# Layer-1 edge features kept three times in memory, the layer-2 feature split moved to later turns, and a standing record in the second pass

### What does this kernel compute?

```python
edge_index = jnp.stack([src, dst])
h = jnp.maximum(_layernorm(x, axis=-1), 0.0)
x = x + _L0_gnn_ref(h, edge_attr_4, edge_attr_8, L0_gnn_W1_s, ..., edge_index)
h = jnp.maximum(_layernorm(x, axis=-1), 0.0)
x = x + _L1_gnn_ref(h, node_vec1, src, dst, edge_attr_4, edge_attr_10, L1_gnn_W_si0, ...)

# layer 1 (_L0_gnn_ref), n = 50000
w = jax.nn.silu(edge_embed @ fc_w1 + fc_b1) @ fc_w2 + fc_b2      # edge_embed: 50000 x 8
xs_e, xv_e = xs[src], xv[src]
...
msg = jnp.concatenate([m0_a, m0_b, m1_a.reshape(-1, MUL0 * 3), m1_b.reshape(-1, MUL1 * 3)], axis=1)
agg = jax.ops.segment_sum(msg, dst, num_segments=n) / np.sqrt(AVG_DEG)

# layer 2 (_L1_gnn_ref)
h = jax.nn.relu(edge_length_embedded @ W_fc1 * (1.0 / np.sqrt(N_BASIS))) * RELU_GAIN   # 50000 x 10
w = h @ W_fc2 * (1.0 / np.sqrt(N_RADIAL))
```

### What does the change do?

Three things are done. (1) The layer-1 parts are stored at rows that lie three apart in a table of 72 rows. Turns 8 to 23 copy a sixteenth of the columns each, from memory to memory, into the two rows beside; from turn 28 on a load takes 72 plain rows, and earlier turns broadcast one row in three. (2) The split of the layer-2 features starts at turn 30 instead of turn 0, with one step in three turns and a third of its stores in each. (3) The table of the second pass has a record 0 of one chunk that stands there always, on padding rows; the last lane may now finish in its 41 steps like the others. With that, nine small copies of weights in the set-up move from ScalarE's queue to SyncE's.

```diff
@@ -71,6 +71,9 @@
 PRE = 8
 EVERY = 3
 SETS = 3
+COPY_AT, COPIES = 8, 16
+COPIED = COPY_AT + COPIES + 4
+SECOND_AT, SECOND_EVERY = 30, 3
 LATE = 6
 LIST_AT = EVERY * STEPS + 7
 FEATS = 2
@@ -136,12 +139,12 @@
 def build(nc, x, node_col, edge_rec, dst_rows, dst_next, row_last, dst_flat, ee, wts, out):
...
-    ee_parts = [nc.dram_tensor(f"ee_parts{k}", [PARTS ** (k + 1) * e.shape[0], EP], BF16, kind="Internal").ap() for k, e in enumerate(ee)]
+    ee_parts = [nc.dram_tensor(f"ee_parts{k}", [PARTS * PARTS * e.shape[0], EP], BF16, kind="Internal").ap() for k, e in enumerate(ee)]
...
             for g in range(PARTS):
                 sp.wait_ge(s_cast, 2 * (g + 1))
-                sp.dma_start(ee_parts[0][g * nf:(g + 1) * nf, :].rearrange("f (p r) -> p f r", p=P), e_parts[:, g * nf:(g + 1) * nf, :]).then_inc(s_parts, 16)
+                sp.dma_start(ee_parts[0][g * nf * PARTS:((g + 1) * nf - 1) * PARTS + 1:PARTS, :].rearrange("f (p r) -> p f r", p=P), e_parts[:, g * nf:(g + 1) * nf, :]).then_inc(s_parts, 16)
             lanes.store(sp, 0)
+            sp.wait_ge(s_wparts, 1)
+            for g in range(PARTS):
+                at = PARTS * PARTS * nf + g
+                sp.dma_start(fc1_parts[at:at + 1, :], w_parts[nf:nf + 1, g, :]).then_inc(s_stack, 16)
+                for j in range(PAIR):
+                    sp.dma_start(b2_parts[j * HALF + g:j * HALF + g + 1, :], b_parts[:, g, :]).then_inc(s_stack, 16)
             lanes.spread(sp, 0)
...
                 for i in range(PARTS):
                     at = i * nf * PARTS + g
                     act.dma_start(fc1_parts[at:at + (nf - 1) * PARTS + 1:PARTS, :], w_parts[0:nf, g, :]).then_inc(s_stack, 16)
-                at = PARTS * PARTS * nf + g
-                act.dma_start(fc1_parts[at:at + 1, :], w_parts[nf:nf + 1, g, :]).then_inc(s_stack, 16)
-                for j in range(PAIR):
-                    act.dma_start(b2_parts[j * HALF + g:j * HALF + g + 1, :], b_parts[:, g, :]).then_inc(s_stack, 16)
...
-            pool.memset(dflt[:, :, 0:2], 0)
+            pool.memset(dflt[:, :, 0:1], ROWS - P)
+            pool.memset(dflt[:, :, 1:2], 0)
...
+    def turn(self, n):
+
+        return divmod(n - SECOND_AT, SECOND_EVERY)
...
-    def sync(self, sp, step):
-        if 0 <= step < self.n:
+    def sync(self, sp, n):
+        step, g = self.turn(n)
+        if 0 <= step < self.n and g == 0:
             c = step
             sp.wait_ge(self.s_ee, 16 * (c + 1))
             if c >= STAGES:
@@ -504,21 +515,23 @@
         if 0 <= step - STAGES < self.n:
             c = step - STAGES
             sp.wait_ge(self.s_cast, self.casts(c, PARTS - 1))
-            sp.wait_ge(self.s_parts, self.parts0 + 16 * PARTS * PARTS * c)
-            for g in range(PARTS):
-                for i in range(PARTS):
-                    at = (i * PARTS + g) * self.nf + c * FEATS
-                    to = self.parts_out[at:at + FEATS, :].rearrange("f (p r) -> p f r", p=P)
-                    sp.dma_start(to, self.part[:, c % STAGES, g, :, :]).then_inc(self.s_parts, 16)
+            if g == 0:
+                sp.wait_ge(self.s_parts, self.parts0 + 16 * PARTS * PARTS * c)
+            for i in range(PARTS):
+                at = (i * PARTS + g) * self.nf + c * FEATS
+                to = self.parts_out[at:at + FEATS, :].rearrange("f (p r) -> p f r", p=P)
+                sp.dma_start(to, self.part[:, c % STAGES, g, :, :]).then_inc(self.s_parts, 16)
         if step == STAGES + self.n:
             sp.wait_ge(self.s_wparts, 2)
-            for g in range(PARTS):
-                for i in range(PARTS):
-                    at = (g * PARTS + i) * self.nf
-                    sp.dma_start(self.fc1[at:at + self.nf, :], self.w_parts[:, g, :]).then_inc(self.s_parts, 16)
-
-    def scalar(self, act, step):
-
+            for i in range(PARTS):
+                at = (g * PARTS + i) * self.nf
+                sp.dma_start(self.fc1[at:at + self.nf, :], self.w_parts[:, g, :]).then_inc(self.s_parts, 16)
+
+    def scalar(self, act, n):
+
+        step, sub = self.turn(n)
+        if sub:
+            return
         for g in range(PARTS):
             c = step - 1 - g
             if 0 <= c < self.n:
@@ -530,8 +543,11 @@
                     act.wait_ge(self.s_rest, self.rests(c, g - 1))
                 act.copy(self.part[:, c % STAGES, g, :, :], self.e[:, c % STAGES, :, :]).then_inc(self.s_cast, 1)
 
-    def vector(self, dve, step):
-
+    def vector(self, dve, n):
+
+        step, sub = self.turn(n)
+        if sub:
+            return
         for g in range(PARTS - 1):
             c = step - 1 - g
             if 0 <= c < self.n:
...
@@ -687,13 +700,13 @@
         self.link(dve, dve.tensor_tensor(done[:, :], self.plan_all[:, STEPS, 0:LANES], self.start[:, :], ALU.subtract))
         self.link(dve, dve.tensor_scalar(done[:, :], done[:, :], 1.0 / GRID, 0.5 / GRID - 0.5, ALU.mult, ALU.add))
         self.link(dve, dve.tensor_scalar(done[:, :], done[:, :], ROUND, -ROUND, ALU.add, ALU.add))
-        self.link(dve, dve.scalar_tensor_tensor(out=done[:, :], in0=done[:, :], scalar=self.ok[:, 0:1], in1=self.cap[:, :], op0=ALU.mult, op1=ALU.min))
+        self.link(dve, dve.tensor_scalar(done[:, :], done[:, :], self.ok[:, 0:1], float(PER_LANE), ALU.mult, ALU.min))
 
         self.link(dve, dve.tensor_scalar(left[:, :], done[:, :], -1.0, float(PER_LANE), ALU.mult, ALU.add))
         self.link(dve, dve.tensor_tensor(prod[:, :, :], self.mask[:, :, :], left[:, :].unsqueeze(1).to_broadcast(wide), ALU.mult))
         self.link(dve, dve.reduce_sum(first[:, :], prod[:, :, :], AX.X))
         self.link(dve, dve.tensor_tensor(left[:, :], first[:, :], left[:, :], ALU.add))
-        dve.tensor_copy(self.tot_i[:, :], left[:, LANES - 1:LANES])
+        dve.tensor_scalar(self.tot_i[:, :], left[:, LANES - 1:LANES], 1.0, None, ALU.add)
         self.link(dve, dve.tensor_tensor(first[:, :], first[:, :], done[:, :], ALU.subtract))
 
         eq = prod[:, 0:TC, :]
@@ -709,7 +722,7 @@
         dve.tensor_tensor(pos[:, :], pos[:, :], rec[:, :, 3], ALU.add)
         self.link(dve, dve.tensor_tensor(flag[:, :], rec[:, :, 3], flag[:, :], ALU.is_ge))
 
-        self.link(dve, dve.tensor_scalar(pos[:, :], pos[:, :], -2.0 * LISTED, None, ALU.add))
+        self.link(dve, dve.tensor_scalar(pos[:, :], pos[:, :], 1.0 - 2.0 * LISTED, None, ALU.add))
         self.link(dve, dve.tensor_tensor(pos[:, :], pos[:, :], flag[:, :], ALU.mult))
         self.link(dve, dve.tensor_scalar(pos[:, :], pos[:, :], 2.0 * LISTED, None, ALU.add))
         dve.tensor_scalar(flag[:, :], self.bound[:, 0:TC], N - 0.5, 2.0 * LISTED, ALU.is_gt, ALU.mult)
...
@@ -779,7 +792,7 @@
     deep = 1 if first else 2
     edge_rec, long_tab, ee, regs = v["edge_rec"], v["long_tab"], v["ee_parts"][layer], v["regs"]
     nrow = ee.shape[0]
-    krad = PARTS * nrow + PARTS if first else nrow
+    krad = nrow + PARTS if first else nrow
     fc1 = v["fc1_parts" if first else "fc1_parts1"]
     second_features = v["second_features"]
     hidden = 64 if first else 100
...
@@ -906,15 +920,22 @@
         def _(sp):
             edges_at, *nodes_at, late = (regs[k * LANES:(k + 1) * LANES] for k in range(SETS + 2))
 
+            thrice = ee.rearrange("(q r) e -> q r e", r=PARTS)
+
+            def copy_features(k):
+
+                cols = slice(k * (EP // COPIES), (k + 1) * (EP // COPIES))
+                sp.dma_start(thrice[:, 1:PARTS, cols], thrice[:, 0:1, cols].to_broadcast([nrow // PARTS, PARTS - 1, EP // COPIES])
+                             ).then_inc(s_copies, 16)
+
             def load_tile(t, j, start):
 
                 if first or t.serial:
                     sp.dma_start(win[:, t.place, j, :], edge_rec[bass.ds(start, P), :]).then_inc(win_in[t.slot], 16)
                 rows = ee[:, bass.ds(start, P)]
-                to = ee_sb[0:PARTS * nrow if first else nrow, t.slot, j, :]
-                if first:
-                    rows = rows.unsqueeze(1).to_broadcast([nrow, PARTS, P])
-                sp.dma_start(to, rows).then_inc(win_in[t.slot], 16)
+                if first and not t.serial and t.n < COPIED:
+                    rows = thrice[:, 0:1, bass.ds(start, P)].to_broadcast([nrow // PARTS, PARTS, P])
+                sp.dma_start(ee_sb[0:nrow, t.slot, j, :], rows).then_inc(win_in[t.slot], 16)
 
             def node_of(t, j):
                 return sp.snap(nodes_at[t.at % SETS][t.lane + j], min_val=0, max_val=N)
@@ -963,6 +984,8 @@
                                     sp.reg_mov(late[k - LATE], nodes_at[t.at % SETS][k])
                         sp.load(nodes_at[t.at % SETS] + edges_at, plan_all[0:1, t.at, :])
                     load_waits(t)
+                    if first and t.n == COPIED:
+                        sp.wait_ge(s_copies, 16 * COPIES)
                     for j in range(PAIR):
                         load_tile(t, j, sp.snap(edges_at[t.lane + j], min_val=0, max_val=EP - P))
                     if first:
@@ -975,6 +998,8 @@
```

(2 more changed lines are left out.)

### What did one profiled run look like?

One profiled execution on the slowest core, in us unless ns is written; L12 is line 12 of the kernel. 1 busy time (PEld: TensorE's weight loads), 2 busy tenths in 40 slices (PEclk: granted clock), 3 DMA queues, 4 the chain that ended last, 5 costly groups with the idle time before them and its releaser, 6 DMA issues. The chain is left out here.

```text
span 2362.3 us, 79413 instructions
## 1 busy us (share of the span) xinstructions
PE 2163.6 (92%) x22034; PEld 2043.5 (87%) x22035; DVE 1914.4 (81%) x8668; ACT 1924.7 (81%) x5178; POOL 1555.4 (66%) x1928
## 2 busy tenths in 40 slices
PE   0679999999999999999999999938999999999995
PEld 0569889889999998899999999828999999999995
DVE  5759888889889888888898989616888888888884
ACT  2658888878888888889899999717999999999994
POOL 4658887777787788777777777306655555555550
PEclk9989999999999999999999999858999999999997
DMA  5755544444454455445444445207887787887781
GB/s 154 169 147 128 128 128 122 130 116 127 126 128 124 132 132 126 117 126 133 133 133 131 130 130 134 90 26 186 206 203 203 197 209 198 205 206 201 203 202 53
DMA packets 498576, 346.78 MB, mean 147 GB/s; under 512 B 188441, under 2 KB 484523, under 8 KB 498139
## 3 DMA queue, kind: packets, MB, share of 16 engines
q1 hardware_dynamic: 400380, 204.91, 34.3%
q0 software_dynamic: 41568, 69.58, 13.4%
q10 hardware_dynamic: 56192, 67.22, 8.2%
HBM read 194.48 MB, written 146.95 MB: 145 GB/s over the span
## 5 line engine op out<-in xcount | busy, mean ns | idle before, releaser
L1035 POOL DMA_INDIRECT xg<-table,from_row x412 | 417.1, 1012 | 339.0 <-DVE msg L1208 205.4
L1597 PE MATMUL out_ps<-w_out,aggT 128*128 128x128 f32 (+1 forms) x4932 | 603.2, 272 | 39.0 <-issue 23.4
L1597 PEld LDWEIGHTS out_ps<-w_out,aggT 128*128 128x128 f32 x4932 | 587.5, 193 | 46.5 <-issue 30.0
L1035 POOL DMA_INDIRECT xg<-in_x,win x412 | 471.7, 1145 | 168.1 <-issue 117.2
L1582 PE MATMUL agg_ps<-sel,msg 128*128 128x128 f32 x3720 | 525.5, 283 | 15.0 <-DVE msg L1208 12.0
L1582 PEld LDWEIGHTS agg_ps<-sel,msg 128*128 128x128 f32 x3720 | 465.1, 195 | 18.3 <-DVE msg L1208 16.5
L1413 ACT ACTIVATE msg<-pw,win 128x64 f32<-128x64 f32 x1236 | 346.7, 364 | 8.4 <-DVE pw L1189 8.4
L1424 ACT COPY aggT<-agg_ps 128x768 f32<-128x768 f32 (+1 forms) x310 | 248.2, 801 | 35.0 <-PE agg_ps L1582 9.5
L1048 POOL TENSOR_TENSOR rs<-ve,neghalf 128x4 f32<-128x4 f32 x207 | 237.6, 1148 | 17.2
L1458 ACT ACTIVATE kept<-out_ps,a_sb 128x320 f32<-128x320 f32 x410 | 193.6, 523 | 50.1 <-PE out_ps L1626 39.3
L1379 ACT ACTIVATE hn<-xn,nmr,rs 128x192 f32<-128x192 f32 x412 | 201.6, 539 | 35.8 <-DVE nmr L1140 35.2
(11 more groups left out here) (195 smaller groups left out, 4973.6 us busy)
## 6 DMA issues: line engine op xcount, KB each, us to landing
base_tab<-kept ACTq DMA_DIRECT2D x205, 320.0 KB
kept<-base_tab SPq DMA_DIRECT2D x205, 320.0 KB
xn<-in_x SPq DMA_DIRECT2D x412, 80.5 KB, 1.9
table<-kept SPq DMA_DIRECT2D x410, 80.0 KB
out<-kept SPq DMA_DIRECT2D x410, 80.0 KB
ee_sb<-ee_parts SPq DMA_DIRECT2D x412, 22.5 KB, 1.7
ee_parts<-part SPq DMA_DIRECT2D x45, 196.0 KB
ee_sb<-ee_parts SPq DMA_DIRECT2D x412, 18.0 KB
```

What stands on the lines that cost most here:

```text
L1035: pool.indirect_dma_start(out=xg[:, t.slot, j, 0:D], out_offset=None, in_=edge_rows, in_offset=bass.IndirectOffsetOnAxis(ap=at, axis=0)).t ...
L1597: ins = pe.matmul(rows[0:NT, j, c0:c1], aggT[:, t.half, j, k, :], w[f"out{k}_"][:, :], start=fresh, stop=True, skip_group_check=not fresh)
```

### How long did it take before?

| | before |
|---|---|
| time, median of 3 runs | 2377.07 us (2372.97 to 2381.69) |
| the profiled execution, its own time | 2364.06 us |
| its span | 2362.3 us |
| granted TensorE clock, mean | 0.959 |
| PE busy | 2163.6 us, 92% |
| PEld busy | 2043.5 us, 87% |
| DVE busy | 1914.4 us, 81% |
| ACT busy | 1924.7 us, 81% |
| POOL busy | 1555.4 us, 66% |

### What was expected?

The prediction took TensorE to set the pace through most of layer 1, save the start, second pass and small stalls. Its terms summed as 2377 - 22 + 4 - 16 + 5 - 25 = 2323 us, 8 times in 10 between 2292 and 2350.

### Did it help?

The kernel now needs 2.9% less time.

| | before | after |
|---|---|---|
| time, median of 10 runs each | 2374.74 us (2360.36 to 2384.51) | 2304.03 us (2294.21 to 2315.58) |
| ratio of the two | | 0.9707, 95% interval 0.9679 to 0.9736 |
| the profiled execution's span | 2362.3 us | 2299.6 us |
| granted TensorE clock, mean | 0.959 | 0.972 |
| PE busy / POOL busy | 2163.6 / 1555.4 us | 2145.1 / 1566.5 us |

The kernel is 71 us faster by the medians; the two profiled spans differ by 62.7 us.

A forecast was written before the change was run, and what follows sets the result against it.

The forecast's parts named there:

- Start: First turns of layer 1: moving the split's 45 stores away saves 15 us for a hole, 7 for clock and gaps, 22 together.
- the hole at 130 to 140 us: Start of layer 1, 130 to 150 us: TensorE worked only 5.3 us while DMA engines were full; 15 us to gain.
- Set-up copies: Set-up: the nine set-up copies, together with the feature copies of turns 8 to 23, give 4 us back.
- a share of 4: Turns 8 to 23 of layer 1: the feature copies and the nine set-up copies together cost 4 us.
- Steady turns: Layer 1: two plain loads free 0.9 us of SyncE a turn, fewer late stores; 35 us at most, 16 taken.
- the 35 so worked out: Steady turns of layer 1: 7 us per 200 us from missing matmuls, 35 us over 1000 us at most.
- Split among busy turns: Turns 30 to 57 of layer 1: the moved split of layer-2 features meets busy engines and costs 5 us.
- Second pass: End of each layer: one chunk instead of two saves 15 us in layer 1, about 10 in layer 2, 25 together.
- the rival of a standing chunk on top: Both second passes: last lane unfinished, +25 us; split's stores also stall gathers, about 2395 us; chance of slower 0.04.

### Why was the prediction right?

The forecast was 2323 us, 54 less than the 2377 it started from, within 2292 to 2350. Measured were 2304.03 us, 71 less than the 2374.74 timed beside it, a ratio of 0.9707; timed again on two chips, the change was worth 54 and 62 us. The direction and all three places of the gain were right. Nearly every term was too small, and the one for the steady turns was priced from a stall that the change does not remove, so that the good total is luck in part.

**The cause as measured.** Three parts carry the gain, and each was undone alone on one chip, where the kernel before took 2359.0 us and the changed one 2304.8. With broadcasts and no copies it took 2324.8 us (20 us lost), with two chunks in each second pass 2323.7 (19 lost), with the layer-2 split back in the first turns 2316.0 (11 lost). That makes 50 of 54 us: the gain is a sum of three parts, the plain loads and the shorter second pass about equal and ahead of the moved split. The split's 11 us is the least certain of them, since its four launches (2308.57 to 2318.84) overlap those of the changed kernel (2302.25 to 2313.73). The plain loads work through SyncE, the queue that issues loads, stores and the plan (where each lane's next steps start, worked out by VectorE every three turns) in one order: issue time on it, not bytes, is what the plain loads save.

Below, a kernel's lead is how much sooner than the kernel before it reaches a turn, dated by the one copy of hT that ScalarE makes in each turn.

**Start: "22 us less", too small.** The forecast had the stores of the split fill the DMA engines and delay the loads of the first turns. With the split alone put back, the hole at 130 to 140 us does come back (no matmul in 10 us, the DMA engines 0.92 busy in the 10 us ahead of it). But the split did more: its first cast stood ahead of turn 0 on ScalarE and waited for its own load until 62.30 us. So turn 0 came 11.9 us later, turn 10 43.5 us later and turn 28 39 us later than in the changed kernel. The cast was in the diff and in the waits of before; the step that failed was to size the start by the one hole at 130 to 150 us.

**Set-up copies.** The nine small copies and the 16 feature copies were given 4 us of cost together. With the split back in the first turns turn 0 was still 3.2 us sooner than before, so that the set-up as changed cost nothing that is seen there; its copies were not put back alone.

**The feature copies cost 15 us, not a share of 4.** Without them the kernel led by 42.2 us at turn 28, with them by 27.1 (25.4 and 22.5 in its repeats). Copies shrunk to 4 bytes a piece, with the same 48 pieces, left 25.3. One copy takes SyncE 0.86 us of issue at either size, 13.8 us for the 16, at a time when each turn's loads still cost two broadcasts and SyncE hardly waits for anything (0.9 us between 98 and 230 us in the changed kernel). So the bytes do not cost, and the issue time is about as long as the loss; what the 48 pieces cost in the DMA engines was not told apart from it. The forecast reckoned with neither that time nor the full queue there.

**Steady turns: "16 us less", right in the mechanism, wrong in the evidence.** The forecast priced late stores by 2,233 matmuls in 1000 to 1200 us against 2,317 in the next 200 us, 7 us per 200. Nearly all of that deficit is one stall at 1000 us (154 matmuls in 20 us at a clock of 0.74), with VectorE's making of the list for the second pass, and the changed kernel has it too, at 960 us (150 matmuls, clock 0.76). It is worth nothing to the change, and that the 16 us taken out of the 35 so worked out came near the 16.5 that turns 66 to 130 gained is luck. The mechanism itself was right: a plain load takes 337 ns to issue instead of 827, and late stores no longer stall VectorE (25.2 us of such waits between 500 and 960 us before, 2.6 after). Against the kernel before the changed one won 16.5 us in turns 66 to 130, and with the split out of the way another 12.3 us in turns 28 to 66: 29 us. One extra issue of 0.81 us a turn, with next to no bytes, took 37 us back (2337.3 against 2300.0 us) and brought 23.3 us of those waits back. That is more than the plain loads had given, and its 48 pieces may have a share in it; but three issues a turn of one piece each, 1.8 us together, also made a turn 2.1 us longer. From turn 130 on, when the plan is done, plain and broadcast loads run at the same pace (every kernel's lead stays within 1 us up to turn 204, save that of the one with three extra issues): there SyncE has room for both.

**Split among busy turns: "costs 5 us", far too small.** It cost 24.5 us in turns 28 to 66 beside plain loads (the lead falls from 27.1 to 14.9 with it and rises from -11.9 to 0.4 without; by the repeats of the changed kernel 18 to 25 us). Beside broadcasts the lead falls by 29.3. How much of that is the engines' casts and how much SyncE's 45 stores take was not tried.

**Second pass: "25 us less", nearly right.** The traces give 19.2 us in layer 1 (a chunk of 17.7 us, from 1555.78 to 1573.47) and 10.2 in layer 2, 29 us. The last lane did finish in its 41 steps, so the rival of a standing chunk on top did not arise.

By the traces: -3 set-up, -39 split out of the start, +15 copies, -29 plain loads, +24.5 split's new place, -29.4 second pass, -61 us in all, near the 62.7 of the spans. The layer-1 terms are differences of leads of single traces, which vary by up to 8 us from one trace to the next. The forecast's -22, +4, -16, +5, -25 have the same signs. The gains were too small by 20 (start), 13 (steady turns) and 4 us (second pass), the costs by 11 and 20, and the errors cancelled in part: a good total says little about its terms.

### What carries over to other kernels?

Add up the issue times on the queue that serves loads and stores in order, for one turn, and set the sum beside the turn. Here, before, the issues of one turn took 4.1 us, 5.5 with the gaps between them (703.70 to 709.24 us), of a turn of 6.6; that was near enough for each issue to count by its time, and a load's shape mattered where its bytes did not. Before a rate is carried over from one stretch to others, look whether its stall repeats: here it was a single one, and not of the kind that the change removes. A preparation moved out of the start is not free where it goes; look whether its new turns have slack on the issuing queue too. Undo each part of a compound change alone and date the turns, since gains and costs of one part may lie in different turns and cancel in the total.

### What did the runs show of the hardware?

- Issue time went by shape. A plain load of 72 rows took 337 ns on SyncE, the same load as a broadcast of 24 rows 827, and a broadcast copy of 48 pieces 859 ns with 4 bytes a piece and 856 with 6,272. The Trainium skill, "Perfetto Trace Analysis", section "DMA Instruction — HWDGE (DVE, Sync)", says that the profiled window of an issue covers the making of the descriptors and not the movement of data; these two numbers agree.
- The Trainium skill, "DMA: Bandwidth & Descriptors", section "Issuing engines are not separate DMA queues", calls the sequencer's time to start a transfer usually small beside the transfer. For one transfer that holds here: a feature load near the end of layer 2 took 1.74 us to land after an issue of the kind that takes 0.37. Yet on a queue that serves everything in order, one more issue of 0.81 us a turn cost 37 us in the kernel.
- A transfer in one piece of 64 bytes, three of them in a row each turn, took 582 ns to issue in the median (188 to 3,352), more than the 337 of 72 rows of 256 bytes. The same page of the Trainium skill, section "Why a DMA increments its semaphore by 16 and not by 1", says that the issuing sequencer itself writes the increments of the engines that a small transfer leaves out; whether that is the reason, no run here shows.
- The changed kernel's own turns differ between traces by up to 8 us at one turn, and the kernel with the second pass of before, whose turns are the same, came out 8.8 us ahead of a repeat of the changed one at turn 204. A part worth less than that can't be read from one trace.
- The stall at turn 130, with VectorE's list for the second pass, cost some 7 us and a dip of the granted clock to 0.74 to 0.76 (for part of it to 0.50, the lower level) in the kernel before and in the changed one alike: in it TensorE stood still for 2.7 us and then ran its matmuls at the lower clock for some 10 us.
